# Layer 2 of a transformer kernel: combines, gathers, weights and bias at other places in the order of work

**Profiler page.** How to read it: one execution, slowest core, us unless ns; L and a number is a source line. 1 busy time by engine, 2 the same in 40 slices (tenths; PEclk the granted TensorE clock), 3 DMA queues, 4 the chain that set the end, 5 groups by cost and what they waited for, 6 DMA issues and landing times.

```text
span 815.2 us, 13985 instructions
## 1 busy us (share of the span) xinstructions
PE 735.3 (90%) x5093; PEld 575.9 (71%) x5093; DVE 562.8 (69%) x1173; ACT 381.7 (47%) x732; POOL 345.9 (42%) x337
## 2 busy tenths in 40 slices
PE   4789998999998999999899989799988988979996
PEld 2578772788874488877268768527988967768885
DVE  7766984475797457698647699656654678787755
ACT  4245137444325743513844431474455656444553
POOL 5354134263233525323425448542041568463624
PEclk9999998999998999999899999999999999999998
DMA  5902001001100100200100042200566621101000
GB/s 190 314 34 76 1 3 57 1 1 35 39 2 3 57 1 1 73 1 4 56 2 1 16 166 87 85 1 16 164 221 193 187 85 34 52 27 33 1 27 27
DMA packets 32195, 48.35 MB, mean 59 GB/s; under 512 B 3648, under 2 KB 26752, under 8 KB 31872
## 3 DMA queue, kind: packets, MB, share of 16 engines
q1 hardware_dynamic: 28048, 38.18, 14.5%
q0 software_dynamic: 3072, 8.39, 3.3%
q10 hardware_dynamic: 1008, 0.88, 0.3%
HBM read 27.32 MB, written 19.92 MB: 58 GB/s over the span
## 4 chain that ended last, share of the span: by engine, by line
PE 65%; DVE 19%; ACT 5%; issue 5%; POOL 3%; DMA 1%; POOLq 0%; SPq 0%; DVEq 0%; ACTq 0%
PE PS L546 40%; PE PS L1943 5%; PE PS L1908 4%; PE PS L1929 3%; ACT union L1457 2%; PE PS L2072 2%; PE PS L1906 2%; PE PS L2049 2%; DVE acc L651 1%; DVE hl L1800 1%; PE PS L1893 1%; DVE mx L1714 1%; PE PS L984 1%; DVE turned L1676 1%; DVE xn L1138 1%
## 5 line engine op out<-in xcount | busy, mean ns | idle before, releaser
L642 POOL TENSOR_TENSOR hid_l<-hid_t,hid_h 128x512 fp32r<-128x512 f32 x64 | 89.0, 1390 | 210.5 <-ACT hid_h L632 210.4
L546 PE MATMUL PS<-xTh,Wh 128*128 128x512 f32 x256 | 112.4, 439 | 2.4 <-ACT hid_t L626 1.7
L1714 DVE TENSOR_REDUCE mx<-PS 128x1 f32<-128x384 f32 (+3 forms) x176 | 102.6, 633 | 12.8 <-PE PS L1908 12.3
L632 ACT ACTIVATE hid_h<-hid_t 128x512 fp32r<-128x512 f32 x64 | 40.4, 631 | 141.8 <-DVE hid_t L637 141.8
L546 PE MATMUL PS<-xTh,Wl 128*128 128x512 f32 x256 | 103.2, 403 | 0.0
L546 PE MATMUL PS<-xTl,Wh 128*128 128x512 f32 x256 | 102.7, 401 | 0.0
L637 DVE TENSOR_TENSOR hid_t<-hid_t,PS 128x512 f32<-128x512 f32 x64 | 43.8, 684 | 62.6 <-PE PS L546 62.1
L626 ACT ACTIVATE hid_t<-PS 128x512 f32<-128x512 f32 x64 | 37.9, 592 | 92.0 <-PE PS L546 92.0
L546 PE MATMUL PS<-Wh,hid_h 128*128 128x256 f32 x256 | 77.6, 303 | 2.4 <-POOL hid_l L642 2.4
L1457 ACT ACTIVATE union<-PS 128x512 f32<-128x512 f32 (+1 forms) x144 | 67.9, 569 | 20.0 <-PE PS L1929 19.6
L546 PE MATMUL PS<-Wl,hid_h 128*128 128x256 f32 x256 | 72.4, 283 | 0.0
(11 more groups left out here) (317 smaller groups left out, 1968.5 us busy)
## 6 DMA issues: line engine op xcount, KB each, us to landing
wraw<-w_ffn_dram SPq DMA_DIRECT2D x8, 768.0 KB, 5.1
wraw<-x_sort SPq DMA_DIRECT2D x24, 256.0 KB, 3.2
y_sort<-oTs SPq DMA_DIRECT2D x24, 256.0 KB, 2.6
x_sort<-oTs SPq DMA_DIRECT2D x1, 4096.0 KB, 15.9
unit_raw<-w_moe_dram SPq DMA_DIRECT2D x1, 3072.0 KB, 11.7
acc<-x_dram SPq DMA_DIRECT2D x4, 512.0 KB, 7.3
x_sort<-oTs SPq DMA_DIRECT2D x1, 2048.0 KB, 21.5
out_dram<-yout SPq DMA_DIRECT2D x4, 512.0 KB, 2.9
```

What stands on the lines that cost most here:

```text
L546: ins = eng.matmul(psum, lhs, rhs, start=first and n == 0, stop=last and n == 3 * len(pairs) - 1)
L632: eng.activation(hid_h[n % 2][m][:, :], hid_t[h % 2][:, :], ACT.Copy).then_inc(XS["hi_done"], 1)
L642: eng.tensor_tensor(hid_l[n % 2][m][:, :], hid_t[h % 2][:, :], hid_h[n % 2][m][:, :].bitcast(F32), ALU.subtract).then_inc(XS["lo_done"], 1)
L1714: emptied(dve.tensor_reduce(mx[:, t, h:h + len(heads)], bank[:, 0:len(heads) * w].rearrange("p (j q) -> p j q", q=w), AX.X, ALU.max), RING ...
```

**Old kernel.**

| | before |
|---|---|
| median of three runs | 814.76 us (812.33 to 818.93) |
| the profiled execution | 816.92 us |
| its span in the profile | 815.2 us |
| TensorE busy | 735.3 us (90%) |
| VectorE busy | 562.8 us (69%) |
| ScalarE busy | 381.7 us (47%) |
| GpSimd busy | 345.9 us (42%) |
| chain that ended last | TensorE 65%, VectorE 19%, ScalarE 5%, issue 5%, GpSimd 3% |

**Task.**

```python
xn = _layernorm(x, axis=-1)
x = x + _L0_attn_ref(xn, ...) + _L0_ffn_ref(xn, ...)
xn = _layernorm(x, axis=-1)
x = x + _L1_attn_ref(xn, w_qkv, w_proj, b_proj) + _L1_ffn_ref(xn, W_fc, W_proj)
...
# inside _L0_attn_ref: the two chosen experts, weighted
top_scores = top_scores / jnp.sum(top_scores, axis=-1, keepdims=True)
selected = expert_outs[tok, top_idx]
moe_out = jnp.sum(selected * top_scores[..., None], axis=1).reshape(b, l, d)
...
# _L1_attn_ref
vk = jnp.einsum('bhen,bhdn->bhed', v_pad, k)
out = jnp.einsum('bhed,bhdn->bhen', vk, q)
out = out[:, :, :-1] / (out[:, :, -1:] + EPS)
return out @ w_proj.T + b_proj
...
# _L1_ffn_ref
h = jnp.square(jax.nn.relu(jnp.einsum('bsd,hd->bsh', x, w1)))
hn = _rms_norm(h)
return jnp.einsum('bsh,dh->bsd', hn, w2)
```

**Patch.** The order of the steps in `LAYER2` is another one; `cmn 3` goes into `fin`; the weights of the last batch are cut into five parts, the first in `MOE`, the others in batch 0; the first six gathers of batch 2 are issued ahead of the loop; the statistics of batch 0 are taken tile by tile in `MOE`; the bias of batches 1 to 3 is added by GpSimd behind the power of the batch before. The number of products and the arithmetic stay the same.

```diff
--- before.py
+++ after.py
@@ -99,17 +99,19 @@
 
 
 
-LAYER2 = ([("cmb", t) for t in range(NT)] + [("stats", 0)]
-          + [("kv", 0), ("kv", 1), ("kv", 2), ("h", 0), ("kv", 3), ("hi", 0), ("h", 1), ("lo", 0), ("q", 0), ("norm", 0)]
-          + [("hi", 1), ("h", 2), ("lo", 1), ("y", 0), ("q", 1), ("hi", 2), ("vk", 0), ("h", 3), ("lo", 2), ("y", 1)]
-          + [("tx", 0), ("hi", 3), ("o1", 0), ("o1", 1), ("h", 4), ("tl", 0), ("lo", 3), ("y", 2), ("o1", 2), ("o1", 3)]
-          + [("bias", 0), ("hi", 4), ("bias", 1), ("h", 5), ("lo", 4), ("tx", 1), ("y", 3), ("ot", 0), ("ot", 1)]
-          + [("hi", 5), ("bias", 2), ("h", 6), ("tl", 1), ("lo", 5), ("y", 4), ("bias", 3)]
-          + [("cmn", 0), ("hi", 6), ("h", 7), ("lo", 6), ("cmn", 1), ("pr", 0), ("y", 5), ("hi", 7), ("pr", 1), ("lo", 7)]
-          + [("cmn", 2), ("y", 6), ("pr", 2), ("pr", 3), ("cmn", 3), ("y", 7), ("sum", 0), ("fin", 0)])
+LAYER2 = ([("wt", 1)] + [("cmb", t) for t in range(NT)] + [("stats", 0)]
+          + [("kv", 0), ("kv", 1), ("kv", 2), ("h", 0), ("kv", 3), ("cmn", 0), ("cmn", 1), ("hi", 0), ("h", 1)]
+          + [("lo", 0), ("q", 0), ("norm", 0)]
+          + [("hi", 1), ("h", 2), ("lo", 1), ("y", 0), ("q", 1), ("hi", 2), ("cmn", 2), ("vk", 0), ("h", 3), ("lo", 2)]
+          + [("y", 1), ("tx", 0), ("hi", 3), ("o1", 0), ("o1", 1), ("h", 4), ("tl", 0), ("lo", 3), ("y", 2)]
+          + [("o1", 2), ("o1", 3), ("bias", 0), ("hi", 4), ("bias", 1), ("h", 5), ("lo", 4), ("tx", 1), ("y", 3)]
+          + [("ot", 0), ("ot", 1), ("hi", 5), ("bias", 2), ("wt", 2), ("h", 6), ("tl", 1), ("lo", 5), ("y", 4)]
+          + [("bias", 3), ("hi", 6), ("h", 7), ("lo", 6), ("wt", 3), ("pr", 0), ("y", 5), ("hi", 7), ("pr", 1), ("lo", 7)]
+          + [("wt", 4), ("y", 6), ("pr", 2), ("pr", 3), ("y", 7), ("sum", 0), ("fin", 0)])
 RING2 = Ring(5, [(s, "act" if s[0] in ("kv", "q") else "dve") for s in LAYER2
                  if s[0] in ("kv", "q", "vk", "h", "o1", "ot", "pr")])
 KEEP = 3
+GATHERED = 6
 
 
 
@@ -125,7 +127,7 @@
 TERN_AT = {0: ("tern", 0), 2: ("tern", 1), 4: ("tern", 2), 13: ("tern", 3), 20: ("tern", 4), 24: ("tern", 5)}
 SEL_AT = {6: ("sel", 0), 8: ("sel", 1), 10: ("sel", 2)}
 UNIT_AT = {3: ("us", 0), 13: ("us", 3), 25: ("us", 4), 33: ("us", 5), 42: ("us", 6)}
-WEIGH_AT = {21: ("wt", 0), 23: ("wt", 1), 31: ("wt", 2)}
+WEIGH_AT = {21: ("wt", 0), 23: ("wt", 1), 31: ("wt", 2), 32: ("wt", 3), 34: ("wt", 4)}
 TERN_GROUPS = [range(0, 22), range(22, 43), range(43, 2 * NG)]
 
 
@@ -231,13 +233,14 @@
         if 5 <= i < 5 + B:
             stage.append(("wq", i - 5))
         stage += {19: [("tt", 0)], 20: [("tt", 1)], 24: [("tt", 2)], 25: [("tt", 3)]}.get(i, [])
-        stage += {21: [("cmb", 0), ("cmb", 1)], 22: [("cmb", 2)], 23: [("cmb", 3)], 24: [("stats", 0)], 25: [("norm", 0)],
+        stage += {14: [("wt", 0)], 21: [("cmb", 0), ("cmb", 1)], 22: [("st", 0), ("st", 1), ("cmb", 2)], 23: [("st", 2), ("cmb", 3)],
+                  24: [("st", 3), ("stats", 0)], 25: [("norm", 0)],
                   26: [("tx", 0), ("tx", 1)]}.get(i, [])
     return stage
 
 
 MOE = moe_stage()
-WEIGH_LATE = {(0, "y", 5): 0, (0, "sum", 0): 1, (1, "y", 2): 2}
+WEIGH_LATE = {(0, "wt", 1): 1, (0, "wt", 2): 2, (0, "wt", 3): 3, (0, "wt", 4): 4}
 
 
 def build(nc, x, cs, mask, ident, tri, w_qkv, w_o, anw, mnw, gate_f, gate_m, gate_b, bias_f,
@@ -809,11 +812,13 @@
                 link(eng.tensor_reduce(small[:, tiles], gexp[:, tiles, :], AX.X, ALU.add))
                 link(eng.reciprocal(small2[:, tiles], small[:, tiles]))
                 link(eng.tensor_tensor(gexp[:, tiles, :], gexp[:, tiles, :], row(small2), ALU.mult))
+            elif part == 3:
                 link(eng.scalar_tensor_tensor(out=comb[1][:, tiles, :], in0=gsc[:, tiles, :], scalar=TOP - 0.5,
                                               in1=gexp[:, tiles, :], op0=ALU.is_lt, op1=ALU.mult))
                 link(eng.tensor_reduce(small[:, tiles], comb[1][:, tiles, :], AX.X, ALU.add))
                 link(eng.reciprocal(small2[:, tiles], small[:, tiles]))
                 link(eng.tensor_tensor(comb[1][:, tiles, :], comb[1][:, tiles, :], row(small2), ALU.mult))
+            elif part == 4:
                 for k in range(TOP):
                     link(eng.scalar_tensor_tensor(out=gexp[:, tiles, :], in0=gsc[:, tiles, :], scalar=float(k),
                                                   in1=comb[1][:, tiles, :], op0=ALU.is_equal, op1=ALU.mult))
@@ -1119,13 +1124,17 @@
             if t == NT - 1:
                 eng.sem_inc(combined, 1)
 
-        def dve_stats(eng, f, b, link):
+        def dve_stats(eng, f, b, link, tiles=range(NT)):
 
             if f == 0:
                 eng.wait_ge(x_in[b], 16)
-            for t in range(NT * b, NT * b + NT):
-                ins = eng.bn_stats(st6[:, t, :], acc[:, t, :])
+            for t in tiles:
+                ins = eng.bn_stats(st6[:, NT * b + t, :], acc[:, NT * b + t, :])
             link(ins)
+            dve_gather_stats(eng, b, link)
+
+        def dve_gather_stats(eng, b, link):
+
             for t in range(NT * b, NT * b + NT):
                 ins = eng.bn_aggr(mv[:, t, :], st6[:, t, :])
             link(ins)
@@ -1587,25 +1596,32 @@
                         .then_inc(w2_split, 1)
             for i in range(TOP * NT):
                 pool_gather(pool, 0, i)
-            for i in range(3):
+            for i in range(6):
                 pool_gather(pool, 1, i)
             pool_rstd(B + 1, 0)
-            for i in range(3, TOP * NT):
+            for i in range(6, TOP * NT):
                 pool_gather(pool, 1, i)
             pool.wait_ge(dn_full, PAIRS)
             pool.memset(bd[:, :, :], 0.0)
             pool.memset(ones[:, :], 1.0)
             pool.memset(v2[:, :, :, D2 + 1:D2 + 2], 0.0)
             pool.memset(v2[:, :, :, D2:D2 + 1], 1.0).then_inc(acts_set, 1)
+
+            def pool_bias(b, t):
+                mine = acc[:, NT * b + t, :]
+                pool.wait_ge(norm_ready, B + b + 1)
+                pool.tensor_tensor(mine, mine, bp2, ALU.add).then_inc(biased, 1)
+
+            for i in range(GATHERED):
+                pool_gather(pool, 2, i)
             for b in range(B):
                 for name, k in LAYER2:
-                    if name == "bias":
-                        mine = acc[:, NT * b + k, :]
-                        pool.wait_ge(norm_ready, B + b + 1)
-                        pool.tensor_tensor(mine, mine, bp2, ALU.add).then_inc(biased, 1)
+                    if name == "bias" and b == 0:
+                        pool_bias(b, k)
                     elif name == "hi":
-                        if b < 2:
-                            pool_gather(pool, b + 2, k)
+                        n = TOP * NT * b + k + GATHERED
+                        if n < 2 * TOP * NT:
+                            pool_gather(pool, 2 + n // (TOP * NT), n % (TOP * NT))
                         pool.wait_ge(h_sq, HB * b + k + 1 + KEEP)
                         if k > 0:
                             pool.wait_ge(h2_added, HB * b + k + 1)
@@ -1619,6 +1635,9 @@
                     elif name == "fin":
                         pool.wait_ge(vs_ready, b + 1)
                         pool.tensor_tensor(rs2[:, :], vs2[:, :], halves[:, 0:NT], ALU.pow).then_inc(rs_ready, 1)
+                        if b < B - 1:
+                            for t in range(NT):
+                                pool_bias(b + 1, t)
 
 
         @block.vector
@@ -1768,8 +1787,10 @@
                     route_step("dve", dve, B - 1, name, k, link)
                 elif name == "cmb":
                     dve_combine(dve, 0, k, link)
+                elif name == "st":
+                    link(dve.bn_stats(st6[:, k, :], acc[:, k, :]))
                 elif name == "stats":
-                    dve_stats(dve, 1, 0, link)
+                    dve_gather_stats(dve, 0, link)
                 elif name == "norm":
                     dve_normalise(dve, 1, 0)
                 elif name == "tx":
@@ -1836,6 +1857,8 @@
                         dve.wait_ge(sums_full, b + 1)
                         dve.tensor_scalar(vs2[:, :], SUMS[:, 0:NT], 1.0 / HID, FEPS, ALU.mult, ALU.add)\
                            .then_inc(vs_ready, 1)
+                        if b < B - 2:
+                            dve_combine(dve, b + 2, NT - 1, link)
                         dve.wait_ge(rs_ready, b + 1)
                         for t in range(NT):
                             ins = dve.scalar_tensor_tensor(
```

**Forecast.** Layer 2 was taken as bound by TensorE as long as VectorE keeps pace. 6.1 + 1.8 + 0.7 - 0.8 = 7.8 us saved, so 814.8 becomes 807.0 us, between 803.0 and 812.0.

**After the run.** New time over old: 0.9902, so faster.

The changed kernel takes 806.12 us (median of nine runs, 804.36 to 809.41), the kernel before beside it 814.7 us (nine runs, 811.1 to 818.93). The ratio is 0.9902, with a 95% interval of 0.9882 to 0.9923: 8.0 us less, give or take 1.7.

What follows compares the result with a forecast made beforehand.

Steps and rivals of the forecast that it cites:

- The main step: Layer 2, batch 1: with the weights and late combines moved away, it falls to near 35.6 us, 6.1 us saved.
- 1.8 for batch 0: Layer 2, batch 0: late combines go, 3.8 us of weights in three pieces come; 1.8 of its 3.6 us excess saved.
- 0.7 for batch 3: Layer 2, batch 3: the bias leaves its crowded end for the gap behind the power, 0.7 us saved.
- 0.8 of cost: Layer 2: new work in the openings, and bias beside VectorE's last products of a batch, cost 0.8 us.
- The openings hold the combines: Layer 2 batch openings: three of four combines move to where VectorE idles, 2.31 us before the second `ht`.
- Ahead of layer 2: Before layer 2: variance up to 1 us sooner, but three more gathers fill GpSimd's 3.75 us idle before `rstd`; 0 saved.
- The way to a slower time that the prediction named: Early gathers make `rstd` and batch 0's first combines 2 us late, weights hold `hl` in batch 0; ends near 817 us.

**Why the prediction was right, and where it was not.**

The forecast was 807.0 us, from 814.8, and the measured time is 806.12. The main step was right, in mechanism and nearly in size. That the total came within 1 us is in part luck: one step failed by 2.0 us and by 3.6 in the trace, and it was offset by 0.6 more in batch 1, by a cost of 0.8 that was not found, and by the clock of the runs compared. Three terms of the sum, 1.8 for batch 0, 0.7 for batch 3 and 0.8 of cost, had been set down without a row behind them.

**The main cause of the gain** is batch 1 of layer 2: 41.70 us before, 35.04 after, 6.7 us. VectorE no longer stands in TensorE's way there: TensorE waited 6.6 us for VectorE in the old batch 1 and 1.3 us in the new one. The forecast was 6.1 saved, from the excess of batch 1 over batch 2, which carries no such work; that step was right. With the old order of VectorE's work put back in batch 1 alone it took 39.71 us, with the combines of both batches back at the end 37.53 (1.5 of it low clock), and the kernels 809.25 and 810.3 us.

Low clock is the lower of TensorE's two levels, 1.2 instead of 2.4 GHz. The old batch 1 had a stretch of it as well: the granted clock averaged 0.96 and the products were busy for 35.10 us, in the new one 1.00 and 33.62. These 1.5 us are no part of the cause. The slow products ran from 724.75 to 728.5, and behind them TensorE still stood for 1.56 us until VectorE's `hl` was there:

```profile
724.23:727.23 3.00, 3.00 (x17) 2.68 (x15) 2.10 (x4) 2.61 (x5) 0.43 (x1) 0.64 0.02 5
727.23:730.23 3.00, 3.00 (x19) 2.77 (x19) 2.92 (x4) 1.75 (x3) 2.85 (x5) 0.79 0.00 0
...
733.24 0.39 PE L2072 MATMUL PS<-w2T,hh 128*128 128x256 f32 x1 [1.56 <-DVE hl L1800]
```

The chain that ended last runs over ScalarE and VectorE there, from 724.6 to 733.2, and holds none of the slow products. TensorE had waited 3.8 us for VectorE ahead of the slow stretch. In the three traces with the old batch 1 its mean clock was 0.96 each time.

**The openings hold the combines**, as forecast: at the start of a batch, where VectorE waits for TensorE, four combine instructions of 2.04 us together fill a gap of 2.31 us, and batches 1 and 2 now take 35.04 and 35.00 us. The 0.8 us set down as a cost of this and of the bias's new place was not found there.

**Batch 0 is the step that failed.** It was to become 1.8 us shorter, with 3.8 us of weights in place of its late combines. It took 40.50 us instead of 38.70. 1.6 us of that is low clock in its opening: the kernel with only the bias of batches 1 to 3 put back has the same work in batch 0, opened it at full clock and took 38.96 us. So even at full clock the batch gained nothing, where 1.8 us were forecast. The term that was mis-sized is the weights: from the first to the last instruction of each piece they held VectorE for 3.3, 2.4 and 0.9 us, 6.6 in all. One product of two operands in SBUF, 0.19 us in layer 1, took 2.83 us, because GpSimd ran a square sum (two instructions) and two tiles of bias back to back over it. With the bias of batch 0 left out, the product took 0.66 us and batch 0 38.38 at the same low clock, 2.1 us less. With all weights but the first part out of batch 0, it took 36.50 us, at full clock. That is 2.2 us less than before the change, from the combines' move and the earlier gathers, which no run separates; the weights, mostly one product that waited for GpSimd, took these 2 us back.

The Trainium skill, page "SBUF — State Buffer", section "SBUF: two separate sides", says that VectorE instructions with two SBUF inputs and GpSimd instructions that read SBUF take one pair of ports in turns, and that the other "fully blocks". The traces agree in kind: the two weight products with two SBUF tensors that met GpSimd's additions were held for 2.83 and 1.78 us (the second was issued 0.29 us ahead of its square sum by the trace), and their neighbours with one tensor, reductions and reciprocals, kept their 0.18 us. The wait was not always one instruction long, though by the page an instruction holds the pair only until it ends: one product waited through four of GpSimd in a row, and with batch 0's bias left out through one.

**Batch 3** was to become 0.7 us shorter by the bias's leaving its end. It became 0.6 shorter: 33.79 us to the end of its products before, 33.15 after, and 33.78 with the bias put back. Right.

**Ahead of layer 2** the forecast was nothing, since three more gathers fill GpSimd's idle time ahead of `rstd`. That held: from the first gather to `rstd`, GpSimd's power that closes the statistics, 17.4 us before, 17.6 after. The forecast did not name one part of the change, the weights in pieces in layer 1; the stretch that holds them is 24.20 us in both traces. The changed trace reached layer 2 7.2 us sooner all the same, 2.7 us of it in one stretch of unchanged code at a clock of 0.98 instead of 0.95, and 1.6 us in the next such stretch at 0.97 instead of 0.95. A kernel with only the parts ahead of layer 2 took 0.9970 of the time before (0.9940 to 0.9999), at a mean clock higher by 0.005.

**What stays open** is a rest. Layer 2 is 5.4 us shorter in the traces, 7.0 with low clock in batch 0's opening set aside, and the medians differ by 8.6 us (8.0 by the ratio). At nearly equal mean clock, 0.9712 and 0.9711, the changed kernel's nine runs average 806.3 us and the twenty runs of the kernel before that were taken beside the experiments 812.9: 6.6 us. So 1 to 2 us of the measured gain go with the clock of the runs compared. That the clock differs by luck between the sets of runs fits all of this. The parts ahead of layer 2 hardly raise it: beside the same twenty runs at 0.9711, three kernels that have all or nearly all of these parts averaged 0.9714, 0.9709 and 0.9690.

The way to a slower time that the prediction named, late `rstd` and weights that hold batch 0, came about in its second half only: in batch 0 `rstd` began 0.4 us after its variance was ready, behind the last of the early gathers, and in batch 1 it had no gather ahead of it. The weights in batch 0 cost 2.4 us and not the whole gain, since batch 1 was rid of the same work.

**What to carry to other kernels.**

Price a move by both ends. A batch that carries none of the work is a good measure for what its removal is worth; what it costs at the new place has to be read from the engines that are busy there, not from the instruction's own duration. A small VectorE product of two SBUF tensors put beside a run of GpSimd work took nine and fifteen times its length here, so look at GpSimd's timeline before choosing the slot. And before two traces of one execution each are subtracted, compare a stretch of unchanged code and its granted clock: here what lay ahead of the layer under change made 7.2 of 12.6 us.

**What the runs showed of the hardware.**

- The mean granted clock of a run tells much of its time. Among the nine runs of the changed kernel those at 0.974 took 804.36 to 805.92 us, those at 0.967 to 0.970 806.12 to 809.41; among twenty of the kernel before, 810.55 us stood at 0.972 and 817.18 at 0.961. About 0.5 us go with 0.001 of clock.
- The low clock in batch 0's opening came in three of the seven traces, those of the changed kernel, of the combines put back and of batch 0's bias left out. The window of the changed kernel's opening, and the fourth product of the opening in the timelines of the kernel before and of the changed one:

```profile
651.05:657.00 5.95, 5.93 (x19) 4.73 (x20) 5.51 (x16) 1.94 (x6) 4.42 (x6) 0.71 0.35 96
```

```profile
659.00 0.40 PE L546 MATMUL PS<-wq_h,xTh 128*128 128x512 f32 x1
```

```profile
652.18 0.63 PE L549 MATMUL PS<-wq_h,xTh 128*128 128x512 f32 x1
```

  The same product takes 0.40 us at full clock and 0.63 at the lower level. TensorE had done 1.09 us of work in the 3 us ahead of the opening in both. The kernel with the bias put back has the same order of work up to there as the changed one and opened at full clock (4.43 us for the 18 products instead of 5.99), so the order of work alone does not decide it. Whether the change makes it likelier, one trace of each kernel does not show. The Trainium skill, page "TensorE: Matmul & The Clock Gate", Part 1, calls the slower level the default, which activity releases, and says that how long it lasts varies from run to run. The traces agree: in the changed kernel the full level came back within the opening (0.63 us for its fourth product, 0.40 for its eleventh), while the products ran without a gap, and the same order of work opened slow in one execution and fast in another.
- Low clock cost time here only where TensorE was the limit: 1.5 us in the opening of batch 0, and nothing near the end of the same batch, where 9.70 us with low clock (in the kernel with the bias put back) stand beside 9.71 without.
- Splitting four statistics instructions into separate steps lost their overlap: 1.39 us for four in a row, 1.72 us for the same four in three steps (0.88, 0.42 and 0.42).
